# Probabilities times V with 32-column stationary tiles in an eight-core graph-transformer kernel

### Which function is being tuned?

```python
def attention_block_0(x, adj):                      # H = 12 heads, HD = 32
    q, k, v = (split_heads(x @ W + b) for W, b in ((Wq, bq), (Wk, bk), (Wv, bv)))
    scores = einsum('bhqd,bhkd->bhqk', q, k) / sqrt(HD) + beta * adj
    scores = where(adj > 0, scores, -9e15)
    out = einsum('bhqk,bhkd->bhqd', softmax(scores), v)
    return merge_heads(out)

def attention_block_2(x, adj):
    scores = einsum('bqhd,bkhd->bhqk', q, k) * D ** -0.5 + (adj + adj)
    scores = where(any(scores != 0, axis=-1), scores, -inf)
    p = nan_to_num(softmax(scores))
    return merge_heads(einsum('bhqk,bkhd->bqhd', p, v)) @ Wo.T + bo

x = layernorm(x + attention_block_0(x, adj))
x = layernorm(x + two_masked_graph_layers(x, adj))   # block 1
x = layernorm(x + attention_block_2(x, adj))
x = layernorm(x + two_directed_graph_layers(x, adj)) # block 3
```

### Which lines change?

V becomes the stationary tile: 32 columns of one head at a time, placed in one of four column groups of the array, with the 128 columns of the transposed probabilities moving. Four heads then lie one under another on the partitions of PSUM, and the product is the transpose of what it was. ScalarE copies it to `oT`, and TensorE turns it back with three 128x128 transposes into the same bank. The row sums now come from ScalarE's exponentials, by an accumulator output on each of the 192 instructions, and the column of ones is gone. `heads_product` waits for all three groups of copied probabilities before its first matmul. The new calls (`turn_heads`, `heads_copy`) are put into the lists; five TensorE calls near them swap places, and `largest` moves up behind `score_max` with a doubled `abs_max`.

```diff
-        self.v = sb("v", [P, 2, H, HD + 1])
+        self.v = sb("v", [P, 2, H, HD])
-        self.abs_max = sb("abs_max", [P, 2, H])
+        self.abs_max = sb("abs_max", [P, 2, 2, H])
+        self.row_sum = sb("row_sum", [P, 2, 2, H])
+        self.oT = sb("oT", [P, CH, P])
 def heads_product(k, g):
         pe.wait_ge(core.v_ready, 2 * k + g + 1)
         bank = bank_pv(k, g)
-        for b in range(3):
-            pe.wait_ge(core.pT_ready, 6 * k + 3 * g + b + 1)
-            if b == 0:
-                banks.claim(bank, core.heads_ready, 2 * k + g + 1)
-            for pos in range(4 * b, 4 * b + 4):
-                h = (pos % CH) * HC + pos // CH
-                mm = pe.matmul(ps[:, bank, h * (HD + 1):(h + 1) * (HD + 1)], core.probs[:, g, pos, :],
-                               core.v[:, g, h, :], start=True, stop=True)
+        pe.wait_ge(core.pT_ready, 6 * k + 3 * g + 3)
+        banks.claim(bank, core.heads_ready, 2 * k + g + 1)
+        for c in range(CH):
+            for i in range(HC):
+                mm = pe.matmul(ps[i * HD:(i + 1) * HD, bank, c * P:(c + 1) * P], core.v[:, g, HC * c + i, :],
+                               core.probs[:, g, CH * i + c, :], start=True, stop=True)
         mm.then_inc(core.pv_done, 1)
+
+    def turn_heads(k, g):
+        bank = bank_pv(k, g)
+        pe.wait_ge(core.heads_copied, 2 * k + g + 1)
+        for c in range(CH):
+            mm = pe.transpose(ps[:, bank, c * P:(c + 1) * P], core.oT[:, c, :], ident[:, :])
+        mm.then_inc(core.heads_turned, 1)
 def exponentials(k, g, b):
+        if k > 1 and b == 0:
+            act.wait_ge(core.heads_ready, 2 * (k - 2) + g + 1)
         for pos in range(4 * b, 4 * b + 4):
             ins = act.activation(core.probs[:, g, pos, :], core.scores[:, g, pos, :], ACT.Exp, scale=-1.0,
-                                 bias=core.neg_max[:, g, pos:pos + 1])
+                                 bias=core.neg_max[:, g, pos:pos + 1],
+                                 accum_out=core.row_sum[:, k % 2, g, pos:pos + 1])
+    def heads_copy(k, g):
+        act.wait_ge(core.pv_done, 2 * k + g + 1)
+        if k > 0 or g > 0:
+            act.wait_ge(core.heads_turned, 2 * k + g)
+        act.activation(core.oT[:, :, :].rearrange("p c q -> p (c q)"), ps[:, bank_pv(k, g), 0:D],
+                       ACT.Copy).then_inc(core.heads_copied, 1)
 def heads_inverse(k, g):
-        dve.wait_ge(core.pv_done, 2 * k + g + 1)
-        out = ps[:, bank_pv(k, g), 0:H * (HD + 1)].rearrange("p (h d) -> p h d", d=HD + 1)
-        chain.done(dve.reciprocal(core.row_inv[:, g, :].rearrange("p (h o) -> p h o", o=1), out[:, :, HD:HD + 1]),
-                   ("row_inv", k, g))
+        dve.wait_ge(core.probs_ready, 6 * k + 3 * g + 3)
+        chain.done(dve.reciprocal(core.row_inv[:, g, :], core.row_sum[:, k % 2, g, :]), ("row_inv", k, g))
 def heads(k, g):
+        dve.wait_ge(core.heads_turned, 2 * k + g + 1)
 # TensorE's list, one pair of the second half
     heads_product(4, 0)
     project_v(5, 0)
+    transpose_x(6, 1)
+    turn_heads(4, 0)
     head_scores(5, 0)
-    transpose_x(6, 1)
 # ScalarE's list, the same graph
     split_high(13)
+    heads_copy(4, 0)
     probs_out(4, 1, 0)
```

More of the change, by code:

```diff
@@ L250, in __init__ @@
         self.pv_done = sem("pv_done")
+        self.heads_copied = sem("heads_copied")
+        self.heads_turned = sem("heads_turned")
         self.heads_ready = sem("heads_ready")
@@ L758, in tensor_program @@
     transpose_x(2, 1)
+    turn_heads(0, 0)
     project_v(1, 1)
@@ L763, in tensor_program @@
     transpose_h(0, 0, 0)
+    turn_heads(0, 1)
     head_scores(1, 0)
@@ L782, in tensor_program @@
     project_v(2, 1)
+    turn_heads(1, 0)
     head_scores(2, 0)
@@ L797, in tensor_program @@
     transpose_probs(2, 0, 0)
+    turn_heads(1, 1)
     transpose_probs(2, 0, 1)
@@ L809, in tensor_program @@
     linear(1, 0, 0, 0)
+    turn_heads(2, 0)
     context(0, 0, 1)
@@ L829, in tensor_program @@
     linear(1, 0, 1, 1)
+    turn_heads(2, 1)
     linear(0, 1, 0, 0)
@@ L836, in tensor_program @@
     transpose_delta(1, 0, 1)
+    linear(2, 0, 0, 0)
     similarity(0, 1, 0)
-    linear(2, 0, 0, 0)
     context(1, 0, 1)
-    similarity(0, 1, 1)
     linear(0, 1, 0, 2)
     heads_product(3, 0)
+    similarity(0, 1, 1)
     transpose_delta(0, 1, 0)
@@ L845, in tensor_program @@
     transpose_h(2, 0, 1)
+    turn_heads(3, 0)
     transpose_delta(2, 0, 0)
@@ L871, in tensor_program @@
     transpose_h(1, 1, 1)
+    turn_heads(3, 1)
     context(2, 0, 1)
@@ L957, in tensor_program @@
     project_k(6, 0)
+    turn_heads(4, 1)
     head_scores(5, 1)
@@ L972, in tensor_program @@
     project_v(6, 0)
+    turn_heads(5, 0)
     head_scores(6, 0)
@@ L982, in tensor_program @@
     left_right(4, 0, 0)
+    turn_heads(5, 1)
     head_scores(6, 1)
@@ L1008, in tensor_program @@
     project_v(7, 0)
+    turn_heads(6, 0)
     head_scores(7, 1)
@@ L1020, in tensor_program @@
     left_right(5, 0, 2)
+    turn_heads(6, 1)
     linear3(5, 0, 0)
@@ L1034, in tensor_program @@
     transpose_delta3(5, 0, 0)
+    turn_heads(7, 0)
     transpose_probs(7, 1, 2)
@@ L1041, in tensor_program @@
     left_right(4, 1, 0)
+    turn_heads(7, 1)
     transpose_h(6, 0, 0)
@@ L1308, in scalar_program @@
     split_high(4)
+    heads_copy(0, 0)
     probs_out(0, 1, 1)
@@ L1313, in scalar_program @@
     normalise(0)
+    heads_copy(0, 1)
     h_out(0, 0, 0)
@@ L1328, in scalar_program @@
     h_out(0, 0, 1)
+    heads_copy(1, 0)
     probs_out(1, 1, 0)
@@ L1341, in scalar_program @@
     exponential(0, 0, 1)
+    heads_copy(1, 1)
     exponentials(2, 1, 0)
@@ L1349, in scalar_program @@
     probs_out(2, 1, 0)
+    heads_copy(2, 0)
     probs_out(2, 1, 1)
@@ L1365, in scalar_program @@
     probs_out(3, 0, 0)
+    heads_copy(2, 1)
     split_high(7)
@@ L1373, in scalar_program @@
     split_high(8)
+    heads_copy(3, 0)
     exponential(0, 1, 0)
@@ L1392, in scalar_program @@
     h_out(1, 1, 1)
+    heads_copy(3, 1)
     normalise(7)
@@ L1447, in scalar_program @@
     exponentials(5, 0, 1)
+    heads_copy(4, 1)
     exponentials(5, 0, 2)
@@ L1463, in scalar_program @@
     exponentials(5, 1, 2)
+    heads_copy(5, 0)
     normalise(17)
@@ L1470, in scalar_program @@
     x_high(7, 1)
+    heads_copy(5, 1)
     exponentials(6, 0, 0)
@@ L1492, in scalar_program @@
     probs_out(6, 1, 0)
+    heads_copy(6, 0)
     h_high3(5, 0, 0)
@@ L1505, in scalar_program @@
     probs_out(7, 0, 0)
+    heads_copy(6, 1)
     exponentials(7, 1, 0)
@@ L1520, in scalar_program @@
     exponential3(5, 0, 0)
+    heads_copy(7, 0)
     linear_copy3(5, 0, 0)
@@ L1532, in scalar_program @@
     linear_copy3(5, 0, 1)
+    heads_copy(7, 1)
     m_high(4, 1, 0)
@@ L1672, in v_out @@
             dve.wait_ge(core.pv_done, 2 * (k - 1) + g + 1)
-        else:
-            dve.wait_ge(core.consts, CONSTS)
         if g == GA and k % PAIRS == 0:
@@ L1677, in v_out @@
         heads = "p (h d) -> p h d"
-        dve.tensor_tensor(core.v[:, g, :, 0:HD], ps[:, bank_v(k, g), 0:D].rearrange(heads, d=HD),
+        dve.tensor_tensor(core.v[:, g, :, :], ps[:, bank_v(k, g), 0:D].rearrange(heads, d=HD),
                           core.v_bias[:, k // PAIRS, :].rearrange(heads, d=HD), ALU.add).then_inc(core.v_ready, 1)
@@ L1687, in score_max @@
                 dve.wait_ge(core.probs_ready, 6 * (k - 1) + 3 * g + 3)
+            if k > PAIRS:
+                chain.wait(("largest", k - 1, g))
         for c in range(CH):
@@ L1696, in largest @@
         dve.wait_ge(core.max_ready, 24 * k + 12 * g + 12)
-        if k > PAIRS:
-            chain.wait(("row_scale", k - 1, g))
-        chain.done(dve.tensor_reduce(core.abs_max[:, g, :], core.scores[:, g, :, :], AX_X, ALU.max,
+        if k > PAIRS + 1:
+            chain.wait(("row_scale", k - 2, g))
+        chain.done(dve.tensor_reduce(core.abs_max[:, k % 2, g, :], core.scores[:, g, :, :], AX_X, ALU.max,
                                      apply_absolute_value=True), ("largest", k, g))
     def heads_inverse(k, g):
-        dve.wait_ge(core.pv_done, 2 * k + g + 1)
-        out = ps[:, bank_pv(k, g), 0:H * (HD + 1)].rearrange("p (h d) -> p h d", d=HD + 1)
-        chain.done(dve.reciprocal(core.row_inv[:, g, :].rearrange("p (h o) -> p h o", o=1), out[:, :, HD:HD + 1]),
-                   ("row_inv", k, g))
+        dve.wait_ge(core.probs_ready, 6 * k + 3 * g + 3)
+        chain.done(dve.reciprocal(core.row_inv[:, g, :], core.row_sum[:, k % 2, g, :]), ("row_inv", k, g))
         if k >= PAIRS:
@@ L1710, in heads_inverse @@
             chain.done(dve.scalar_tensor_tensor(
[L1711 to L1714, removed]
+                out=core.row_scale[:, g, :], in0=core.abs_max[:, k % 2, g, :], scalar=0.0,
+                in1=core.row_inv[:, g, :], op0=ALU.not_equal, op1=ALU.mult), ("row_scale", k, g))
     def heads(k, g):
-        out = ps[:, bank_pv(k, g), 0:H * (HD + 1)].rearrange("p (h d) -> p h d", d=HD + 1)
         if k < PAIRS:
@@ L1720, in heads @@
```

(31 more changed lines are left out.)

### What did one profiled run look like?

One profiled execution on the slowest core, in us unless ns is written; L12 is line 12 of the kernel. 1 busy time (PEld: TensorE's weight loads), 2 busy tenths in 40 slices (PEclk: granted clock), 3 DMA queues, 4 the chain that ended last, 5 costly groups with the idle time before them and its releaser, 6 DMA issues.

```text
span 464.7 us, 9276 instructions; the slowest of 8 cores (458.1 to 464.7 us)
## 1 busy us (share of the span) xinstructions
PE 421.3 (91%) x3170; PEld 393.0 (85%) x3170; DVE 317.7 (68%) x1173; ACT 212.7 (46%) x521; POOL 178.8 (38%) x312
## 2 busy tenths in 40 slices
PE   7585999999899899999889899999999999999870
PEld 6584998998899699988779899999999999989740
DVE  2352483846768777868899768665867645789885
ACT  4116576544731522513435565275762445253531
POOL 2200332016415526347423542032252273375665
PEclk9887999999999999999999999998999999999995
DMA  7992410100121000110101411010010000000011
GB/s 183 207 153 81 108 52 2 52 1 1 53 59 44 2 0 1 53 51 0 53 2 30 118 59 52 2 52 2 1 51 1 1 11 2 12 1 19 17 36 68
DMA packets 15214, 19.73 MB, mean 42 GB/s; under 512 B 1344, under 2 KB 15168, under 8 KB 15168
## 3 DMA queue, kind: packets, MB, share of 16 engines
q1 hardware_dynamic: 15168, 19.14, 15.8%
HBM read 17.57 MB, written 1.57 MB: 41 GB/s over the span
## 4 chain that ended last, share of the span: by engine, by line
PE 66%; DVE 14%; SPq 6%; issue 6%; POOL 4%; ACT 2%; DMA 2%; DVEq 0%; ACTq 0%; POOLq 0%
PE psum L103 14%; PE psum L105 13%; PE psum L104 13%; PE psum L580 9%; PE psum L567 5%; SPq L435 4%; PE psum L658 3%; DMA raw<-in_L_gnn_WlT_dram 2%; PE psum L620 2%; PE psum L628 2%; PE psum L559 2%; DVE scores L1690 1%; PE psum L715 1%; POOL z L2774 1%; DVE ln_stats L1937 1%
## 5 line engine op out<-in xcount | busy, mean ns | idle before, releaser
L103 PE MATMUL psum<-high,hT_low 128*128 128x384 f32 x192 | 69.3, 361 | 0.3 <-ACT linear L1268 0.3
L1170 ACT ACTIVATE probs<-scores,neg_max 128x128 f32<-128x128 f32 x192 | 60.4, 394 | 12.5 <-DVE neg_max L1690 10.2
L105 PE MATMUL psum<-high,hT_high 128*128 128x384 f32 x192 | 64.6, 336 | 0.0
L104 PE MATMUL psum<-low,hT_high 128*128 128x384 f32 x192 | 64.4, 335 | 0.0
L1690 DVE CUSTOM_DVE_ANT_0 scores<-psum,edge_bias 128x128 f32<-128x128 f32 x192 | 43.2, 284 | 6.6 <-issue 3.1
L103 PE MATMUL psum<-xT_high,low 128*128 128x256 f32 x144 | 43.6, 303 | 3.8 <-DVE xT_low L1654 2.9
L580 PEld LDWEIGHTS psum<-v,probs 128*128 128x128 f32 x384 | 44.2, 192 | 0.5 <-issue 0.2
L580 PE MATMUL psum<-v,probs 128*128 128x33 f32 x384 | 44.5, 274 | 0.0
L103 PE MATMUL psum<-hT_high,low 128*128 128x256 f32 x144 | 42.0, 292 | 0.6 <-DVE hT_low L1878 0.6
L104 PE MATMUL psum<-xT_low,high 128*128 128x256 f32 x144 | 41.3, 287 | 0.0
L105 PE MATMUL psum<-xT_high,high 128*128 128x256 f32 x144 | 41.2, 286 | 0.0
(11 more groups left out here) (159 smaller groups left out, 1116.2 us busy)
## 6 DMA issues: line engine op xcount, KB each, us to landing
out_dram<-x SPq DMA_DIRECT2D x8, 192.0 KB, 1.9
x<-in_x_dram SPq DMA_DIRECT2D x1, 1152.0 KB, 14.3
raw<-in_L_gnn_WlT_dram SPq DMA_DIRECT2D x2, 576.0 KB, 6.8
raw<-in_L_gnn_WsT_dram SPq DMA_DIRECT2D x2, 576.0 KB, 6.4
raw<-in_L_gnn_WrT_dram SPq DMA_DIRECT2D x2, 576.0 KB, 4.1
raw<-in_L_gnn_W_leftT_dram SPq DMA_DIRECT2D x2, 576.0 KB, 3.8
raw<-in_L_gnn_W_rightT_dram SPq DMA_DIRECT2D x2, 576.0 KB, 4.1
raw<-in_L_gnn_W_linT_dram SPq DMA_DIRECT2D x2, 576.0 KB, 3.9
```

Source lines behind the costliest of these rows:

```text
L103: pe.matmul(out, sl, mh, start=(i == 0), stop=False)
L104: pe.matmul(out, sh, ml, start=False, stop=False)
L105: last = pe.matmul(out, sh, mh, start=False, stop=(i == n - 1))
L1170: ins = act.activation(core.probs[:, g, pos, :], core.scores[:, g, pos, :], ACT.Exp, scale=-1.0, bias=core.neg_max[:, g, pos:pos + 1])
```

### What were the times without the change?

| | |
|---|---|
| time, median of 3 runs | 468.57 us (467.48 to 469.75) |
| profiled execution, first to last instruction of its slowest core | 464.7 us (cores 458.1 to 464.7) |
| profiled execution's own device time | not listed apart from the three runs |
| TensorE matmul busy (PE) | 421.3 us, 91% |
| TensorE weight load busy (PEld) | 393.0 us, 85% |
| VectorE busy (DVE) | 317.7 us, 68% |
| ScalarE busy (ACT) | 212.7 us, 46% |
| GpSimd busy (POOL) | 178.8 us, 38% |
| chain that ended last | PE 66%, DVE 14% |

### What did the forecast say?

TensorE was taken to bound the kernel: 28.6 us saved on the product less 7.8 us of turning nets about 21 us; less 6 to 8 us for ScalarE, a gain of about 14 us, so 454 us, range 443 to 473 us.

### What happened to the run time?

The edit cost 7.4% of the run time.

The changed kernel takes 503.5 us (median) against 468.78 us for the kernel before: a ratio of 1.0742, with a 95% interval of 1.0702 to 1.0781. It is 35 us slower; a gain of 14 us was forecast. One of its four executions took 536.9 us, with the four cores of one die at a granted clock of about 0.79, and the ratio leaves it out; the other three took 501.9 to 504.2 us.

The account below looks back on a forecast made before the run.

Parts of the forecast that it names:

- the turns: Transposing the heads back on TensorE: 48 transposes at 0.16 us each, 7.8 us of added work.
- four column groups working at the same time: In the attention product on TensorE: four tiles run side by side, 15.9 us in place of 44.5, saving 28.6 us.
- The strongest case against: Column groups do not overlap, product keeps 2.7 us per problem, turning adds 7.8 us: about 480 us; any slowdown given 0.19.
- almost one for one: Between 60 and 360 us, where TensorE is nearly always busy, its saved time comes off the kernel's end almost fully.
- ScalarE's lateness: At the start and in the last attention stretch, transposes wait for exponentials and the turn for its copy: 6 to 8 us lost.
- the turn's wait for its copy: TensorE's transposes back wait for ScalarE's copy; counted within the 6 to 8 us taken back, with no separate size.
- accumulator reads: On ScalarE's exponentials: 192 reads of 197 ns, up to 38 us; with copies, 60.4 us becomes some 106 us.

### Why was the prediction wrong?

**The main cause.** Turning the heads back, a copy by ScalarE and three transposes by TensorE for each of the 16 attention problems, costs 33.9 us: without the copies and the turns the kernel takes 469.65 us in place of 503.5 us. Most of it is not the work of turning. With the copies and transposes all made, but VectorE scaling the product directly instead of waiting for them, the kernel takes 480.64 us, so 22.9 us come from VectorE getting its input later, and the other 11.0 us go with the work of turning and its waits on TensorE and ScalarE. VectorE takes its list in order, and its scaling stands at a place in it where the old product was ready. The product's result now has to pass ScalarE's queue and then the turn's place in TensorE's list, behind projections or other long calls. From the product's end to the written heads it took 1.5 us in the mean and takes 5.1 us now. The place in TensorE's list is the larger part of this: with the copies left out and a constant tile turned at the same place, it still takes 4.6 us, and the kernel 493.64 us. Another place for the turn was not tried. VectorE stands idle 27.1 + 23.8 = 50.9 us ahead of the scaling, where it had waited 15.2 us for the old product. All that stands behind it in VectorE's list comes late, and so does the release of the PSUM bank that the next head scores need (TensorE waited 4.8 us for that alone). TensorE's idle time rose from 43.4 to 84.6 us; without the copies and the turns it is 68.4 us, so not all of the rise comes from them.

The Trainium skill, page "PSUM — Partial Sum Buffer", section "Engine vs sequencer instructions", calls the queues of ScalarE and VectorE strict FIFO; the trace agrees: with only the scaling waiting, VectorE sat idle 3.36 us with `hT_low` of another graph behind the scaling, whose inputs had been written by 301.95 us, 5.5 us before the scaling began.

**What the prediction had right.** It counted on the four column groups working at the same time. They do, taken in turn: the product fell from 44.5 to 14.4 us (forecast 15.9), and the turns take 8.4 us on TensorE (forecast 7.8). The strongest case against, that the groups would not overlap, did not come about; the kernel became slower by another way, which was not on the list. The Trainium skill, page "TensorEngine Tiling (Array Packing)", section "Key Properties", says that different tiles can load weights and multiply in parallel; the trace agrees with the same 14.4 us.

**The step that failed.** The prediction said that TensorE time saved in a stretch where TensorE is nearly always busy comes off the end almost one for one, and took 6 to 8 us back for ScalarE's lateness, the turn's wait for its copy included. It counted the turn as 7.8 us of work on TensorE and a copy, and put at nothing what VectorE, which reads what is turned, and the calls behind it lose by the delay; the turn measured 33.9 us, 22.9 of them by this delay. A busy engine was taken for one that no other engine could hold up. In the kernel before, TensorE idled 0.0 us ahead of the product and 1.7 us ahead of the head scores; in the changed kernel it idles 10.6 and 8.0 us there. The rule of one for one fails even without the turn: with the copies and turns left out TensorE is busy 22.1 us less than in the kernel before, but idle 25.0 us more, and no time is gained.

**The rest was sized wrong too.** The accumulator reads were put at up to 38 us of ScalarE; their records add up to 36.9 us, but they overlap, and ScalarE is busy only 15.5 us more for them. Leaving them out gives back 9.5 us, which is by itself more than the 6 to 8 us set aside for all of ScalarE's lateness. The single wait for all three groups of copied probabilities was not priced at all: TensorE idles 10.6 us ahead of the product, and with a product that need not wait for the third group the kernel takes 496.1 us, 7.4 us less. These differences are each taken alone from the changed kernel and do not simply add up.

**What stays open.** With neither turn nor accumulator outputs the kernel still takes 464.17 us, a gain of about 4 us for a product that is 30 us shorter. TensorE idles 65.0 us there, 21.6 us more than in the kernel before. Of this, 9.7 us stand ahead of the product; which of the other waits hold the remainder was not taken apart. The granted clock also fell in some stretches (0.88 from 150 to 200 us, where it had been 1.00; TensorE was busy 44.44 us of that stretch, before 48.33). It is not the main cause, as core 0 lost 28.4 us at 0.965 against 0.967. How much it adds on the other cores was not measured by itself; the slowest core, at 0.934, was busy 8.3 us longer than core 0 and ended 10.7 us later.

### What carries over to other kernels?

When a busy engine's work is cut by a detour through other engines, price the detour by the time from the old producer's end to the reader's end, and look at what stands behind that reader in its list and which buffer it frees. Here that time rose from 1.5 to 5.1 us in the mean of 16 attention problems, and it outweighed 22 us of net TensorE work saved. If a product comes out transposed, moving the reader later in its list, or giving the result a buffer that nobody needs soon, belongs to the same change; neither was tried here.

### What was not expected of the hardware?

- The order of the column groups matters. Taken in turn over the four groups, 192 matmuls of 128 moving columns (384 instructions) took 14.4 us of TensorE, 37 ns for an instruction. With up to three matmuls in a row on one group they took 28.4 us, 74 ns for an instruction, in a kernel otherwise the same but for waiting four heads at a time. Little of that is the waiting: the 24 instructions of one attention problem took 0.86 us in turn, and 1.59 us the other way where no wait fell between them.
- An accumulator read on ScalarE lasts 192 ns in the records but costs 15.5 us / 192 = 81 ns, or 89 ns by the kernel without these outputs, where ScalarE was busy 219.0 us in place of 236.0. The next exponential starts under the read: one read lasted from 305.08 to 305.27 us, and the exponential behind it began at 305.18 us.
